# Context projections of three attentions: 192 channels as two overlapping blocks of 128 rows, with the 64-row rests of two steps issued together

### What does this kernel compute?

```python
B, T, D, NC, DC = 16, 100, 256, 361, 192
# first attention (4 heads of 64): layernorm of the context, keys and values of the latents appended
kv = concatenate([layernorm(ctx) @ Wkv.T, layernorm(x) @ Wlkv.T], axis=1)   # Wkv.T: 192 x 512
k, v = rmsnorm(kv[..., :256]), kv[..., 256:]
# second attention (8 heads of 64)
k, v = ctx @ Wk, ctx @ Wv                # 192 x 512 each
# third attention (4 heads of 64)
k, v = ctx @ Wk.T, ctx @ Wv.T            # 192 x 256 each
# each: out = softmax(q @ k.T * scale [masked in the first]) @ v, then @ Wo + bo, gated, added to x
```

### Which lines change?

The context of the first three attentions lies in SBUF as two blocks of 128 rows, channels 0 to 127 and 64 to 191 (the weights, gains and biases likewise). Steps are paired. The first step of a pair takes block 0 whole and then its rest, channels 128 to 191, from the upper 64 partitions of block 1; the second takes block 1 whole and its rest, channels 0 to 63, from the lower 64 partitions of block 0. `pair_blocks` issues the two whole products, `pair_rests` later the two rests, side by side, mostly just ahead of scores. The values of the last 128 context rows are computed in halves of the columns, one by each step of a pair. The order of steps is new in all three attentions, on TensorE and on ScalarE.

```diff
+REST = DC - P
+BLOCKS = ((0, P), (REST, DC))
-EARLY = ((0, 1, 5), (0, 1, 2), (0, 1, 2), (0, 1, 2))
-GROUPS = (
-    ((2, 6, 8, 3), (4, 9, 10, 7)),
-    ((3, 4), (5, 6), (7,), (8,)),
-    ((3, 4), (5, 6)),
-    ((3, 4),),
-)
+X_STEP, Q_STEP = 0, 3
+KEY_PAIRS = {1: ((1, 2), (4, 5)), 2: ((1, 2),)}
+VALUE_PAIRS = {1: ((6, 7), (8, 9)), 2: ((4, 5),)}
+STEPS = (12, 10, 6, 5)
+FIRST_PAIRS = ((5, 6), (7, 11))
...
+        def two_blocks(phase, name):
+            src = a[name]
+            w = sb(name, [P, 2, src.shape[-1]])
+            for r, (lo, hi) in enumerate(BLOCKS):
+                loads.append((phase, w[:, r, :], src[lo:hi, :]))
+            return w
... ScalarE, second and third attention
+                    for n in late_values(L, t):
+                        step(t, j, n)
+                    if more:
+                        step(t + 1, 1 - j, X_STEP)
+                    exp(t, j, 0)
+                    exp(t, j, 1)
+                    if started:
+                        o_copy(t - 1, 1 - j)
+                    for p in range(1, PAIRS[L]):
+                        if more:
+                            for n in beside_scores(L, p):
+                                step(t + 1, 1 - j, n)
+                        exp(t, j, 2 * p)
+                        exp(t, j, 2 * p + 1)
+                        if more and p == 1:
+                            step(t + 1, 1 - j, Q_STEP)
... TensorE
+                def part_of(t, j, n, r, rest):
+                    c = 1 - r if rest else r
+                    lo, hi = (REST * c, REST * (c + 1)) if rest else (0, P)
+                    if L == 0:
+                        keys = (r if n in FIRST_PAIRS[0] else 2) * P
+                        cols = slice(0, 512) if n in FIRST_PAIRS[0] else slice(D * r, D * (r + 1))
+                        return ((J_bank[parity_of(t, n)][:, 0:cols.stop - cols.start], CT[j][lo:hi, c, keys:keys + P],
+                                 wkv0[lo:hi, c, cols]),)
+                    dst = step_bank(L, t, j, n)
+                    if n in sum(KEY_PAIRS[L], ()):
+                        m = sum(KEY_PAIRS[L], ()).index(n)
+                        return ((dst[:, 0:NC], wk[L][lo:hi, c, m * P:(m + 1) * P], CT[j][lo:hi, c, 0:NC]),)
+                    last = CT[j][lo:hi, c, 2 * P:3 * P]
+                    if L == 1 and n >= 8:
+                        return ((dst[:, 0:256], last, wv[1][lo:hi, c, 256 * r:256 * (r + 1)]),)
+                    whole = (dst[:, 0:VN], CT[j][lo:hi, c, r * P:(r + 1) * P], wv[L][lo:hi, c, 0:VN])
+                    if L == 1:
+                        return (whole,)
+                    return (whole, (dst[:, 256:384], last, wv[2][lo:hi, c, P * r:P * (r + 1)]))
+                def pair_blocks(t, j, pair):
+                    for r, n in enumerate(pair):
+                        if L == 0:
+                            wait_for(pe, s.copied, order_of(t, n) - 1)
...
+                        for i, (to, lhs, rhs) in enumerate(part_of(t, j, n, r, False)):
+                            nc.tensor.matmul(to, lhs, rhs, start=(i == 0), stop=False, skip_group_check=True)
+                def pair_rests(t, j, pair):
+                    parts = [part_of(t, j, n, r, True) for r, n in enumerate(pair)]
+                    for i in range(len(parts[0])):
+                        for r in range(2):
+                            to, lhs, rhs = parts[r][i]
+                            ins = nc.tensor.matmul(to, lhs, rhs, start=False, stop=True, skip_group_check=True)
+                            if i == len(parts[0]) - 1:
+                                ins.then_inc(s.proj.sem, 1)
... TensorE, second and third attention
+                    if late_values(L, t):
+                        pair_rests(t, j, late_values(L, t))
+                    scores(t, j, 0)
+                    scores(t, j, 1)
+                    if more:
+                        step(t + 1, 1 - j, X_STEP)
+                    if started:
+                        o_turn(t - 1, 1 - j)
                     for p in range(PAIRS[L]):
+                        if more:
+                            pair_blocks(t + 1, 1 - j, beside_scores(L, p + 1))
                         probs_turn(t, j, 2 * p)
                         probs_turn(t, j, 2 * p + 1)
+                        if p + 1 < PAIRS[L]:
+                            if more:
+                                pair_rests(t + 1, 1 - j, beside_scores(L, p + 1))
+                            scores(t, j, 2 * p + 2)
+                            scores(t, j, 2 * p + 3)
                         if p == 0 and started:
                             project(t - 1, 1 - j)
...
+                        if p == 0 and more:
+                            step(t + 1, 1 - j, Q_STEP)
                         weigh(t, j, 2 * p)
                         weigh(t, j, 2 * p + 1)
... TensorE, first attention
+                    if follows(t, 1):
+                        pair_rests(t + 1, 1 - j, FIRST_PAIRS[1])
                     scores(t, j, 0)
                     scores(t, j, 1)
+                    ahead(t, q, (0, 1))
                     if started:
                         o_turn(t - 1, 1 - j, (q + 2) % RING)
+                    if follows(t, 2):
+                        pair_blocks(t + 2, j, FIRST_PAIRS[0])
+                    probs_turn(t, j, 0)
+                    probs_turn(t, j, 1)
+                    if follows(t, 2):
+                        pair_rests(t + 2, j, FIRST_PAIRS[0])
+                    scores(t, j, 2)
+                    scores(t, j, 3)
+                    if started:
+                        project(t - 1, 1 - j)
+                    ahead(t, q, (2,))
+                    weigh(t, q, 0)
+                    weigh(t, q, 1)
+                    ahead(t, q, (8, 3, 4, 9, 10))
+                    if follows(t, 2):
+                        pair_blocks(t + 2, j, FIRST_PAIRS[1])
+                    probs_turn(t, j, 2)
+                    probs_turn(t, j, 3)
+                    weigh(t, q, 2)
+                    weigh(t, q, 3)
```

More of the change, by code:

```diff
@@ L32 @@
 PAIRS = (2, 4, 2, 0)
-EARLY = ((0, 1, 5), (0, 1, 2), (0, 1, 2), (0, 1, 2))
-GROUPS = (
-    ((2, 6, 8, 3), (4, 9, 10, 7)),
-    ((3, 4), (5, 6), (7,), (8,)),
-    ((3, 4), (5, 6)),
-    ((3, 4),),
-)
-STEPS = tuple(len(e) + sum(len(g) for g in gs) for e, gs in zip(EARLY, GROUPS))
+EARLY = {3: (0, 1, 2)}
+GROUPS = {3: ((3, 4),)}
+X_STEP, Q_STEP = 0, 3
+KEY_PAIRS = {1: ((1, 2), (4, 5)), 2: ((1, 2),)}
+VALUE_PAIRS = {1: ((6, 7), (8, 9)), 2: ((4, 5),)}
+STEPS = (12, 10, 6, 5)
 NORMS = (2, 1, 1, 2)
@@ L50 @@
 NS, TOPS, DQ = 64, 8, 64
-AHEAD = (0, 1, 5, 2, 6, 8, 3, 4, 9, 10, 7)
-ALONE = (0, 1, 5, 6, 2, 3, 4, 7)
+AHEAD = (0, 1, 5, 6, 2, 8, 3, 4, 9, 10, 7, 11)
+ALONE = (0, 1, 5, 6, 2, 3, 4, 7, 11)
+OF_NEXT = (8, 9, 10)
+FIRST_PAIRS = ((5, 6), (7, 11))
 BY_STEP = {5: 0, 6: 1, 3: 4, 4: 3, 7: 2}
@@ L136, in order_of, with parity_of, late_values, beside_scores @@
 def order_of(t, n):
[L138 to L143, removed]
+    if n not in OF_NEXT:
+        return ALONE.index(n) if isinstance(t, int) and t == 0 else 9 + 12 * (t - 1) + AHEAD.index(n)
+    return 9 + 12 * t + (n - 8 if isinstance(t, int) and t == B - 1 else AHEAD.index(n))
+def parity_of(t, n):
     if isinstance(t, int):
         return order_of(t, n) % 2
-    return ((j + 1 if n < 8 else j) + AHEAD.index(n)) % 2
+    return (1 + AHEAD.index(n)) % 2
 def place_of(L, t, n):
     return KEYS_FIRST.index(n) if L == 1 and isinstance(t, int) and t == 0 else n
+def late_values(L, t):
+    return () if L == 1 and isinstance(t, int) and t == 0 else VALUE_PAIRS[L][-1]
+def beside_scores(L, p):
+    return (KEY_PAIRS[L] + VALUE_PAIRS[L])[p - 1]
+def copied_by(L, t):
+    return STEPS[L] if L == 1 and isinstance(t, int) and t == 0 else VALUE_PAIRS[L][-1][0]
 def steps_of(L, t):
@@ L287, in ctx_column, with two_blocks_column @@
             return w
+        def two_blocks_column(phase, name):
+            w = sb(name, [P, 2])
+            loads.append((phase, w[:, 0:1], a[name][:, 0:1]))
+            loads.append((phase, w[0:REST, 1:2], a[name][REST:P, 0:1]))
+            loads.append((phase, w[REST:P, 1:2], a[name][0:REST, 1:2]))
+            return w
         def row(phase, name):
@@ L296, in flamingo_kernel @@
         wq = [resident(2 * L or "wlkv", n, 2) for L, n in enumerate(("L0_WqT", "L1_Wq", "L2_WqT", "L3_Wq"))]
-        wk = [None] + [resident(2 * L, n, 2, HALF) for L, n in ((1, "L1_Wk"), (2, "L2_WkT"))]
+        wk = [None] + [two_blocks(2 * L, n) for L, n in ((1, "L1_Wk"), (2, "L2_WkT"))]
         wk3 = resident(6, "L3_WkT", 2)
-        wv = [None] + [resident(2 * L, n, 2, HALF) for L, n in ((1, "L1_Wv"), (2, "L2_WvT"), (3, "L3_Wv"))]
-        wkv0 = resident("wkv", "L0_WkvT", 2, HALF)
+        wv = [None] + [two_blocks(2 * L, n) for L, n in ((1, "L1_Wv"), (2, "L2_WvT"))] + [resident(6, "L3_Wv", 2, HALF)]
+        wkv0 = two_blocks("wkv", "L0_WkvT")
         wlkv0 = resident("wlkv", "L0_WlkvT", 2)
```

(174 more changed lines are left out.)

77 lines of the change are left out of this document (31 added, 46 removed).

### Where does the old version spend its time?

How to read it: one execution, slowest core, us unless ns; L and a number is a source line. 1 busy time by engine, 2 the same in 40 slices (tenths; PEclk the granted TensorE clock), 3 DMA queues, 4 the chain that set the end, 5 groups by cost and what they waited for, 6 DMA issues and landing times.

```text
span 1796.9 us, 31011 instructions
## 1 busy us (share of the span) xinstructions
PE 1619.2 (90%) x9150; PEld 1153.7 (64%) x9150; DVE 981.3 (55%) x3200; ACT 624.8 (35%) x1772; POOL 333.5 (19%) x465
## 2 busy tenths in 40 slices
PE   6898899859999999999999999799998998887787
PEld 2555555659999866666666667567776446665555
DVE  4778787542222244444444435645555666884764
ACT  3555555412323233333333333133332004552232
POOL 4555555320000130000000000100000122333000
PEclk8999999869999989999999989899998999998887
DMA  4000005248999610000000000100000001310000
GB/s 109 15 18 20 20 19 146 65 138 298 321 327 319 232 41 13 7 12 12 12 12 6 1 4 16 31 26 19 19 25 1 27 25 35 91 56 1 1 19 19
DMA packets 86297, 115.80 MB, mean 64 GB/s; under 512 B 16610, under 2 KB 77762, under 8 KB 81090
## 3 DMA queue, kind: packets, MB, share of 16 engines
q1 hardware_dynamic: 82722, 110.43, 19.1%
q0 software_dynamic: 2432, 4.34, 0.8%
q10 hardware_dynamic: 1056, 0.01, 0.0%
HBM read 104.51 MB, written 6.95 MB: 62 GB/s over the span
## 4 chain that ended last, share of the span: by engine, by line
PE 73%; issue 9%; DVE 7%; ACT 4%; DMA 2%; POOL 2%; ACTq 1%; SPq 0%; DVEq 0%; POOLq 0%
PE bank L2293 14%; PE bank L2406 8%; PE bank L2589 7%; PE bank L2379 5%; PE bank L2682 5%; PE bank L2352 5%; PE bank L2390 4%; PE bank L2436 4%; PE bank L2603 3%; PE bank L2344 3%; PE bank L2635 3%; PE bank L2651 3%; PE bank L2754 2%; DMA work<-in_F_b1c 2%; DVE work L1542 1%
## 5 line engine op out<-in xcount | busy, mean ns | idle before, releaser
L1052 ACT ACTIVATE work<-bank,work 100x361 f32<-100x361 f32 (+1 forms) x272 | 158.9, 591 | 253.5 <-DVE work L1542 231.6
L1551 DVE COPY work<-bank 128x300 f32<-128x300 f32 (+1 forms) x272 | 123.2, 490 | 175.6 <-PE bank L2390 174.9
L2406 PEld LDWEIGHTS bank<-work 128*100 128x100 f32 x1760 | 185.4, 171 | 45.5 <-issue 31.4
L2406 PE MATMUL bank<-work 128*100 128x64 f32 (+1 forms) x1760 | 188.2, 258 | 4.2 <-DVE work L1551 4.2
L2589 PE MATMUL bank<-work 128*128 128x128 f32 x1216 | 144.4, 277 | 3.7 <-DMA work<-in_F_b1c 3.7
L1905 DVE SCALAR_TENSOR_TENSOR work<-bank,work 128x128 f32<-128x128 f32 x160 | 56.1, 351 | 163.8 <-PE bank L2589 151.6
L2589 PEld LDWEIGHTS bank<-work 128*128 128x128 f32 x1216 | 142.0, 193 | 5.3 <-issue 3.5
L1542 DVE TENSOR_REDUCE work<-bank 100x1 f32<-100x361 f32 x208 | 101.8, 528 | 70.9 <-PE bank L2379 65.7
L823 POOL TENSOR_TENSOR work<-work,neg_half 100x1 f32<-100x1 f32 x96 | 52.5, 547 | 391.8 <-DVE work L1498 390.1
L2379 PE MATMUL bank<-work 64*100 64x361 f32 (+1 forms) x512 | 119.0, 542 | 1.1 <-ACT work L1037 0.6
L2293 PE MATMUL bank<-L_WkvT,work 96*128 96x512 f32 x192 | 98.2, 637 | 15.8 <-ACT work L1013 14.9
(11 more groups left out here) (306 smaller groups left out, 2907.9 us busy)
## 6 DMA issues: line engine op xcount, KB each, us to landing
work<-in_F_w SPq DMA_DIRECT2D x58, 1024.0 KB, 5.5
work<-in_ctxT SPq DMA_DIRECT2D x64, 135.4 KB, 2.1
work<-in_ctx SPq DMA_DIRECT2D x32, 192.0 KB, 2.5
work<-in_F_b SPq DMA_DIRECT2D x20, 128.0 KB, 5.8
work<-sorted_x SPq DMA_DIRECT2D x20, 128.0 KB, 2.5
sorted_y<-work SPq DMA_DIRECT2D x20, 128.0 KB, 5.3
work<-in_ctx SPq DMA_DIRECT2D x32, 78.8 KB, 2.4
F_weight<-in_F_w SPq DMA_DIRECT2D x2, 1024.0 KB
```

Of the source, the lines that this page charges most:

```text
L1052: nc.scalar.activation(pr[:, 0:NK], S_bank[k][0:T, 0:NK], ACT.Exp, bias=nmax[k][0:T, :], accum_out=rsum[j][0:T, h:h + 1]).then_inc(s.exped ...
L1551: nc.vector.tensor_copy(PT[k][:, 0:CH, :], PT_bank[k][:, 0:CH * T].rearrange("p (c t) -> p c t", c=CH)).then_inc(s.probs_copied.sem, 1)
L2406: ins = nc.tensor.matmul(to, PT[k][:, c, :], values, start=(c == 0), stop=(c == CH - 1))
```

### How long did it take before?

| | before |
|---|---|
| median of 3 runs | 1802.91 us (1797.72 to 1804.09) |
| span of the profiled execution | 1796.9 us |
| TensorE, VectorE, ScalarE, GpSimd busy, whole span | 90%, 55%, 35%, 19% |
| TensorE busy at 100 to 200 us (first attention) | 90.43 of 100 us, granted clock 1.00; VectorE 80.12 |
| TensorE busy at 800 to 900 us (second attention) | 97.14 of 100 us, granted clock 1.00; VectorE 43.66 |
| TensorE busy at 1200 to 1300 us (third attention) | 95.31 of 100 us, granted clock 1.00; VectorE 55.85 |
| chain that ended last | TensorE 73%, issue 9%, VectorE 7%, ScalarE 4% |

### Faster or slower?

Change in run time: -4.0%.

The median is 1728.26 us (1725.72 to 1730.62, 4 runs), against 1800.32 us before. The ratio is 0.9601 (95% interval 0.9569 to 0.9632): 72 us less.

What follows compares the result with a forecast made beforehand. The prediction took TensorE to set the pace where the change acts: 1803 us, less 70 us of work, plus about 4 us of waits, is 1737, rounded to 1735 us; range 1712 to 1764 us.

Steps and rivals of the forecast that it cites:

- TensorE sets the pace, so shorter work shortens the stage: Second attention: TensorE is busy 97% of every 100 us, almost back to back, so shorter TensorE work should shorten the stage.
- The price of a pair of rests, read from two scores that already shared the array, and 70 us of work saved: All three attentions: two rests cost about 0.7 us instead of 1.32; per batch 1.0, 2.3, 1.1 us saved, 70 us in all.
- Key pairs: Pairs of key steps over the context: each pair should save 0.6 us through its two rests.
- the 512-column value pair: Second attention, value steps of 1.71 us at 512 columns: the pair should save 0.7 us.
- The pair for the last 128 context rows: Second attention, last pair of value steps: scaled by columns, it should save 0.4 us.
- A new wait of 19 us where nothing stands any more between the last turning of the probabilities and their weighting: TensorE waits for VectorE's two copies of the turned probabilities: some 0.4 us per batch, 19 us over 48 batches.
- The wait for the queries' input should go: TensorE's 0.47 us wait before the queries' product goes, as scores and a projection stand in front: 15 us over 32 batches.
- The first attention's waits for ScalarE left as they are: First attention: TensorE's waits for ScalarE were assumed unchanged, with no gain or loss counted.
- Without the overlap of the rests, 1822 us: Strongest way to a slower kernel: rests don't overlap, 70 us gone, new waits cost 19 us; slower had chance 0.03.

### Why was the prediction right, and where it was off?

The forecast was 1735 us; the kernel took 1728.26 us. The main cause of the 72 us is the one forecast: the two 64-row rests of a pair run at the same time on the two halves of the array, so a pair of projections over 192 rows takes three passes instead of four. With both rests put on the same half and everything else left as changed, the kernel took 1791.43 us, and 63 of the 72 us were gone. That the total came so close is luck in part, as larger misses by stage cancel (see the end of this section).

*TensorE sets the pace, so shorter work shortens the stage.* Right: in the second attention it is busy 98% of the time after the change too. One batch there took 25.33 us before (scores at 814.73 to scores at 840.06) and takes 22.60 us after. The 2.73 us agree with the work saved, 2.35 us, and two waits of 0.47 and 0.24 us that went, less one of 0.31 us that came. The stage gained 35.9 us and not 16 times as much (43.7 us): from its first value product to its first output product it took 44.8 us before and 44.5 us after, with a wait of 4.6 us for VectorE's copies in it, and its last two batches, at the end of the preparing, gained 0.8 and 1.2 us.

*The price of a pair of rests, read from two scores that already shared the array, and 70 us of work saved.* Right in sum. Key pairs save 0.69 us each (0.6 forecast) and the 512-column value pair 0.68 us (0.7). The pair for the last 128 context rows is the term that was mis-sized: scaled by columns it should have saved 0.4 us and saves 0.29 us (1.75 us before, 0.92 + 0.54 us after), as halving the columns leaves each pair of passes at more than half its time (0.92 against 1.77 us, 0.54 against 0.97 us).

*What stands next to the rests.* The forecast used one price for a pair of rests and did not ask what stands beside it. The two scores from which it was read took 0.78 us, and the forecast put 0.7 us without a reason; the measured 0.71 us bore that out by luck. It holds ahead of other 64-row products, and elsewhere the pair took 0.81 us. With most rests moved away from the scores, to right behind their whole products, the kernel took 1751.04 us, 23 us more: some 0.3 us for each further change of the array to halves and back. So the place ahead of the scores carries 23 us of the gain.

*A new wait of 19 us where nothing stands any more between the last turning of the probabilities and their weighting.* Right in kind: TensorE's wait for VectorE's copies went from 4.2 to 23.4 us. The size agrees by luck: the wait of each batch was 0.31 us in the second and third attention, not 0.4 us, some 15 us over 48 batches, and the 23.4 us hold a few single longer waits, the longest of 4.6 us. With the last rests put into that gap the kernel took 1716.22 us, and the wait was 5.9 us.

*The wait for the queries' input should go.* Right: 15.8 us in 30 waits before, and no longer among the waits after.

*The first attention's waits for ScalarE left as they are.* This step failed. Of the three, one of 9.5 us in 16 waits went. It stood ahead of the queries' product, whose PSUM bank ScalarE still had to copy out; in the new order the turned input is the last to use that bank, and the weighting and a group of transposes stand between. The wait for ScalarE's copy of the turned context went from 14.9 to 12.2 us, the third stayed at 9.3 us, and a new one came, of 2.9 us in 15 waits. The first attention gained 12.6 us, where its work less the new wait (1.0 - 0.4 us in each of 16 batches) made 9.6 us. But its batches follow each other at 20.2 us instead of 20.8 us, and 5.9 of the 12.6 us come from the last two batches alone; which part of the new order gave these was not tested.

*Without the overlap of the rests, 1822 us.* Wrong in size: with both rests on the same half the kernel took 1791.43 us. The forecast charged the new wait of 19 us here and left out the 15 us of the queries' wait that it had set against it, so by its own terms this was 1807 us; and measured, the new order without the overlap was 9 us faster than the kernel before, not slower.

By stage the sums of the forecast were 10, 38 and 19 us (first to third attention, waits included); measured were 12.6, 35.9 and 24.7 us, the last with the squared experts in it. Of these 24.7 us the distance from batch to batch explains 1.26 us x 16, some 20 us; some 3 us more lie between the squared experts' first product and the third attention's first output product. In the profiled execution 6 us came back in a part that was not changed. That these differences nearly cancel in the sum is luck.

### What carries over to other kernels?

Where a contraction leaves a remainder of half the array, as 192 = 128 + 64 here, cut it into one whole product and a half-height rest, and lay out the operand so that two rests lie on opposite halves of the partitions: two rests then cost about one (0.71 us for two of 361 columns, where one pass took 0.66 us). Smaller remainders were not tried. Put such rests next to other half-height products, since going from whole to halves and back has its price (0.3 us here), and before moving work out of a gap look at which copy the next instruction waits for: the work may have been hiding it.

### What did the runs show of the hardware?

By their recorded starts, products on different halves of the array are not held in the order in which they are issued. With both rests on the upper half, the score of the lower half, issued behind both, started at 803.34 us, 0.01 us after the first rest began and 0.40 us ahead of the rests' following instructions (803.74 us). Its result came no earlier for that: VectorE, which waited for this score alone, began to read it at 804.89 us, after the second rest had ended (804.81 us).

Going from whole products to halves and back once more cost about 0.3 us (3.62 us for a key pair with its turning and scores, against 3.27 us), larger than the 0.1 to 0.17 us expected from the scores' 0.78 against 0.70 us: the groups on both sides of the rests and the scores grew too, and not the scores alone.
